# A decoder layer in one kernel: the self attention's rounds in another order

## The diff under test

The list of steps in `self_part` gets another order, and a round more at its end. Within a round:

- `values(e)`, `scaled(e)`, `turned(o)` and `copy_aw(o)` move into the next round, behind its `scores` and `tops` (they stand there as `values(e - 2)`, `turned(o - 2)` and so on).
- the turns of x and o move behind `v` and `q`, and their copies on ACT between the two halves of the exps.
- `weigh(e)` is listed directly behind `exps(e)`, and `evict_q`, the second `scaled`, and `norm_x` or `norm_o` and `stats` stand between the two `weigh`.
- `k` and `wo` are split three quarters to one quarter around `turned(e)`, where they were split in halves.
- `mean_square` and `rms` move from the end of the even round into the odd round, `evict_k` from the end of the even round to the odd round, `add_x` and `store_x` from the end of the odd round into the next even one.
- the cross rounds in the last seven rounds begin a round later, because there is one more.

```diff
-    for w in range(-9, 2 * NB + 3):
+    for w in range(-9, 2 * NB + 4):
         b, odd = divmod(w, 2)
         e, o = 2 * w, 2 * w + 1
         late = b - 2 == NB - 1
         do("scores", w)
+        do("tops", e)
+        do("tops", o)
+        do("values", e - 2)
+        do("scaled", e - 2)
+        do("turned", o - 2)
+        do("copy_aw", o - 2)
         if odd:
             do("load_x", b + 5)
+            do("evict_k", b + 2)
+            do("v", b + 1)
             do("turn_x", b + 4)
+            do("mean_square", b - 1)
+            do("rms", b - 1)
+        else:
+            do("add_x", b - 3)
+            do("store_x", b - 3)
+            do("q", b + 2)
+            do("turn_o", b - 2)
+        if odd and late:
+            do("add_x", b - 2)
+            do("store_x", b - 2)
+        if e >= 4 * NB + 8 - AHEAD:
+            for n in range(2):
+                cross_round(do_cross, 2 * (e - (4 * NB + 8)) + n)
+        do("exps", e)
+        do("weigh", e)
+        if odd:
             do("copy_x", b + 4)
             do("low_xt", b + 4)
         else:
-            do("turn_o", b - 2)
             do("copy_o", b - 2)
             do("low_ot", b - 2)
-        do("tops", e)
-        do("tops", o)
+            do("evict_q", b + 2)
         do("values", o - 2)
         do("scaled", o - 2)
-        if odd:
-            do("v", b + 1)
+        if odd and not late:
             do("wo", b - 2, 0)
-        else:
-            do("q", b + 2)
+        if not odd:
             do("k", b + 2, 0)
             if late:
                 do("wo", b - 2, 0)
-        do("exps", e)
         do("exps", o)
-        do("weigh", e)
-        if not odd:
-            do("evict_q", b + 2)
+        if odd:
+            do("norm_o", b - 1)
+            do("stats", b + 5)
+        else:
+            do("norm_x", b + 4)
+        do("weigh", o)
         do("turned", e)
-        do("weigh", o)
         do("copy_aw", e)
         if odd:
-            do("wo", b - 2, 1)
+            if not late:
+                do("wo", b - 2, 1)
             do("evict_v", b + 1)
-            do("norm_o", b - 1)
         else:
             do("k", b + 2, 1)
             if late:
                 do("wo", b - 2, 1)
             do("other_q", b + 2)
-            do("norm_x", b + 4)
-            do("evict_k", b + 2)
             do("square", b - 1)
-            do("mean_square", b - 1)
-            do("rms", b - 1)
-        do("values", e)
-        do("scaled", e)
-        if e >= 4 * NB + 6 - AHEAD:
+        if o >= 4 * NB + 8 - AHEAD:
             for n in range(2):
-                cross_round(do_cross, 2 * (e - (4 * NB + 6)) + n)
-        do("turned", o)
-        do("copy_aw", o)
-        if odd or late:
-            do("add_x", b - 2)
-            do("store_x", b - 2)
-        if odd:
-            do("stats", b + 5)
-        if o >= 4 * NB + 6 - AHEAD:
-            for n in range(2):
-                cross_round(do_cross, 2 * (o - (4 * NB + 6)) + n)
+                cross_round(do_cross, 2 * (o - (4 * NB + 8)) + n)
...
             def project(bk, w, n, parts):
 
                 p2, h = divmod(n, 2)
-                for i in parts:
-                    for c in range(4):
+                for part in parts:
+                    i, c2 = divmod(part, 2)
+                    for c in (2 * c2, 2 * c2 + 1):
...
-                project(5, 0, n, (0, 1)).then_inc(S["p_q"], 1)
+                project(5, 0, n, (0, 1, 2, 3)).then_inc(S["p_q"], 1)
...
-                    project(6, 1, n, (1,)).then_inc(S["p_k"], 1)
+                    project(6, 1, n, (3,)).then_inc(S["p_k"], 1)
...
-                project(6, 1, n, (0,))
+                project(6, 1, n, (0, 1, 2))
...
-                for c in (2 * half, 2 * half + 1):
+                for c in ((3,) if half else (0, 1, 2)):
```

## The program it belongs to

```
x = x + self_attention(layernorm(x))

q = (x @ Wq) * scaling              # 32 half heads of 16
k =  x @ Wk                         # 32 half heads of 16
v =  x @ Wv                         # 16 heads of 32
aw = softmax(q k^T + causal)        # for each half head
aw = aw[first] - lam * aw[second]   # for each head
attn = aw @ v
attn = attn * rsqrt(mean(attn * attn) + 1e-5) * (1 - lambda_init)
return attn @ Wo
```

## The kernel as it stood

| | before |
|---|---|
| median of 3 runs | 3894.31 us (3889.6 to 3896.97) |
| profiled execution | 3892.88 us, span 3891.0 us |
| PE busy | 3702.6 us, 95% of the span |
| DVE, ACT, POOL busy | 2866.0, 2340.2, 1796.1 us |
| HBM traffic over the span | 158 GB/s |
| granted clock of PE, mean | 0.983 |

### Profiler output for the unedited kernel

How to read it: one execution, slowest core, us unless ns; L and a number is a source line. 1 busy time by engine, 2 the same in 40 slices (tenths; PEclk the granted TensorE clock), 3 DMA queues, 4 the chain that set the end, 5 groups by cost and what they waited for, 6 DMA issues and landing times.

```text
span 3891.0 us, 74126 instructions
## 1 busy us (share of the span) xinstructions
PE 3702.6 (95%) x24778; PEld 2916.7 (75%) x24778; DVE 2866.0 (74%) x5969; ACT 2340.2 (60%) x5418; POOL 1796.1 (46%) x2121
## 2 busy tenths in 40 slices
PE   7999999879999999999899999999999999999999
PEld 6888888634444444444489999999999999999998
DVE  5777777657888888888647777777777777777333
ACT  5777777647777777776625555555555555555221
POOL 2232232234555555555325566665556665655210
PEclk9999999879999999999899999999999999999999
DMA  5000000033334444344237999999999999998421
GB/s 205 23 23 26 26 23 21 20 104 117 117 121 127 123 125 128 117 136 143 67 105 227 265 263 261 266 268 265 267 266 267 267 266 266 266 264 236 158 90 60
DMA packets 290168, 621.37 MB, mean 160 GB/s; under 512 B 70000, under 2 KB 78576, under 8 KB 289664
## 3 DMA queue, kind: packets, MB, share of 16 engines
q1 hardware_dynamic: 224640, 464.01, 36.6%
q0 software_dynamic: 64000, 150.52, 16.1%
q10 hardware_dynamic: 1152, 2.10, 0.1%
HBM read 459.93 MB, written 155.98 MB: 158 GB/s over the span
## 4 chain that ended last, share of the span: by engine, by line
PE 77%; ACT 9%; DVE 8%; issue 3%; SPq 1%; DMA 1%; POOL 0%; ACTq 0%; DVEq 0%; POOLq 0%
PE ps L539 17%; PE ps L541 16%; PE ps L540 16%; PE ps L722 6%; ACT PA L927 5%; PE ps L526 5%; PE ps L683 4%; PE ps L705 4%; PE ps L816 2%; PE ps L842 2%; ACT PX L994 2%; PE ps L566 2%; DVE aw L1230 2%; PE ps L643 2%; DVE WD L1475 1%
## 5 line engine op out<-in xcount | busy, mean ns | idle before, releaser
L539 PE MATMUL ps<-WG,XT 128*128 128x352 f32 x2304 | 766.6, 333 | 8.0 <-DVE XT L1504 5.4
L540 PE MATMUL ps<-WG,XT 128*128 128x352 f32 x2304 | 745.0, 323 | 0.0
L541 PE MATMUL ps<-WG,XT 128*128 128x352 f32 x2304 | 745.0, 323 | 0.0
L994 ACT ACTIVATE PX<-ps 128x1024 f32<-128x1024 f32 x512 | 523.0, 1021 | 263.3 <-PE ps L705 218.0
L1327 DVE TENSOR_REDUCE NM<-ps 128x2 f32<-128x1024 f32 x512 | 622.5, 1219 | 72.0 <-PE ps L683 55.6
L1821 POOL DMA_INDIRECT sum<-YO,TI x224 | 399.4, 1783 | 499.1 <-issue 400.1
L1140 ACT ACTIVATE HS<-ps 128x352 f32<-128x352 f32 x288 | 133.7, 464 | 564.8 <-PE ps L541 518.4
L1468 DVE TENSOR_TENSOR WG<-WL,WG 128x704 fp32r<-128x704 f32 x528 | 450.2, 883 | 26.2 <-ACT WG L1107 26.1
L1510 DVE TENSOR_TENSOR HS<-ps,HS 128x352 f32<-128x352 f32 x288 | 151.0, 524 | 427.5 <-ACT HS L1140 360.7
L539 PEld LDWEIGHTS ps<-WG,XT 128*128 128x128 f32 x2304 | 434.4, 189 | 9.1 <-DVE XT L1504 6.3
L540 PEld LDWEIGHTS ps<-WG,XT 128*128 128x128 f32 x2304 | 434.7, 189 | 0.0
(11 more groups left out here) (275 smaller groups left out, 8516.3 us busy)
## 6 DMA issues: line engine op xcount, KB each, us to landing
WL<-in_w_gate SPq DMA_DIRECT2D x128, 704.0 KB
WL<-in_w_up SPq DMA_DIRECT2D x128, 704.0 KB
DL<-in_w_down SPq DMA_DIRECT2D x128, 512.0 KB
kq_parts<-HL SPq DMA_DIRECT2D x64, 512.0 KB, 3.0
KS<-kq_parts SPq DMA_DIRECT2D x384, 64.0 KB
QS<-kq_parts SPq DMA_DIRECT2D x384, 64.0 KB
DL<-in_w_down SPq DMA_DIRECT2D x128, 192.0 KB
CB<-sum POOLq DMA_DIRECT2D x64, 256.0 KB, 3.0
```

The lines of the kernel that those rows point to most:

```text
L539: pe.matmul(out_, lh(0), rh(0), start=first, stop=False)
L540: pe.matmul(out_, lh(0), rh(1), start=False, stop=False)
L541: return pe.matmul(out_, lh(1), rh(0), start=False, stop=last)
L994: act.activation(PX[:, n % 4, :, :], ps[:, 5 * 512:7 * 512], ACT.Exp, scale=0.25).then_inc(S["a_px"], 1)
```

## Forecast, written ahead of the run

It took the circle scores, exps, weigh(o), turned(o), scores, not PE, to set the 11.28 us round. Savings 10 + 6 + 4 = 20 from 3892.9 gave 3873, and 3874 as median; own range 3866 to 3882, wide range 3843 to 3890.

## On the chip

Faster: a run takes 0.73% less time than it did.

| | before | after |
|---|---|---|
| median | 3892.76 us of 4 runs (3889.6 to 3896.97) | 3863.74 us of 4 runs (3860.26 to 3871.09) |
| profiled execution, span | 3892.88, 3891.0 us | 3862.47, 3860.7 us |
| ratio | | 0.9927, 95% interval 0.9909 to 0.9945 |

A forecast was written before the change was run, and what follows sets the result against it.

The forecast's parts named there:

- two of the rivals: norm_o not held by POOL (3845, chance 0.20); gain eaten by further POOL waits, pair 22.5 (3883, chance 0.18).
- The circle and its removal: Scores, exps, weigh(o), turned(o), scores set 11.28 us; with it opened, PE's own work sets odd rounds at 10.45.
- norm_o late and held: Odd round, DVE: norm_o waits for rms until 9.58, POOL's low_xt adds 1.07, so weigh(o) starts at 12.14, not 10.39.
- Its rival (not held): POOL does not hold norm_o: both rounds near 10.5, pair 21.05, time 3845; chance 0.20.
- The even round: Late weigh(o) delays turned(o-2), tops and exps: even round 11.55; low_ot holding weigh(e)'s fourth product adds 0.26.
- The short POOL steps: POOL's short stats steps beside weigh(o): allowed for by taking 0.4 us a pair from 0.31 to 0.56.
- rms holds weigh(e): Rival: in odd rounds POOL's 2.91 us power holds weigh(e)'s products; pair 23.9, 24 us slower, 3917; chance 0.10.
- Steady stretch: Rounds 5 to 57, 26 pairs: 0.4 us saved per pair, 10 us, bounds 8 to 15.
- Rounds 57 to 62: No low_xt or stats behind rms, so no delay: 64 us for 70.34, 6 us saved.
- Head: Rounds 0 to 4, mostly without rms: 4 us saved, between 0 and 8.
- Tail: Behind the last scores, cross rounds, last wo and store_x keep their order: 0, and 3 either way.
- SP has a round's slack: SP queues only loads and stores of x here, so add_x and store_x half a round later cost nothing.

The follow-up runs named there:

- Experiments 1: Changed kernel with norm_o moved from the odd round into the next even round, behind the first scaled: 3841.68 us, ratio 0.9884 to the kernel before.
- experiment 2: Changed kernel with POOL's part of low_xt placed behind POOL's part of stats of the same round: 3848.26 us, one run.
- experiment 8: Changed kernel with norm_o in the next even round, plus eight loads of x instead of five ahead of the zeros: 3841.13 us, ratio 0.9866 to before.
- experiment 5: Changed kernel with k and wo in halves again and POOL's low_ot held back until weigh(e)'s four products are done: 3870.07 us, one run.
- experiment 3: Changed kernel with POOL's sum of low_xt done twice in a row: 3871.66 us, one run.

## Looking back

### Why the prediction was right, step by step

**The number.** 3863.74 lies within 3843 to 3890, but 2 us below the forecast's own 3866 to 3882. The wide range takes in two of the rivals as well, so the time alone says little of the mechanism; the rounds do.

**The circle and its removal: right.** Odd round 10.45 forecast, 10.52 measured.

**norm_o late and held: right, almost to the hundredth.** Forecast from the start of scores: `norm_o` at 9.58, held 1.07, `weigh(o)` at 12.14. Measured: 9.64 (417.33 - 407.69), 1.08 (1.76 - 0.68), 12.15 (419.84 - 407.69). One held row of before was enough, since its neighbours were the same. Experiments 1 and 2 show it as the cause. Its rival (not held) was priced well too, at 21.05 for the pair and 3845: where `norm_o` was taken out of the way, the pair took 21.02 and the kernel 3841.68.

**The even round:** forecast 11.55, with 0.26 more for `low_ot`; measured 11.50. The hold is there (2.17), but the products are done at 10.15 after scores (406.34 - 396.19) where 10.43 was forecast, and of the 0.26 a wait of 0.17 is what came. I had taken 0.4 us a pair out of 0.31 to 0.56; it was 0.55. The short POOL steps that I allowed for cost nothing: `weigh(o)` beside them takes 1.15.

**rms holds weigh(e): refuted.** The products at 414.64 ran in 1.14 inside the power of 414.03 to 416.94.

**The terms that were mis-sized.** Steady stretch 10 forecast, 18.1 measured: 14.3 from the pairs, and 3.5 from one long round of before, which I had overlooked when I took the 52 rounds in the earlier trace rows as equal. Rounds 57 to 62: 6, measured 4.9, with one round of 14.40 in it at a granted clock of 0.65. Head: 4, a term that I gave without working it out; measured 1.4, where two executions of one kernel differ by 3.9. Tail: 0, measured 6.0, where the same two differ by 10.0. So it can't be told whether the change did any of the tail's 6.0 or how much of the head's gain was lost, and this stays open. The sum of 20 fell 10 us short of the span's 30.3: the steady stretch gave 8 more and the tail 6, which may be chance, and the other two gave 4 less.

**The step that failed: "SP has a round's slack".** In the head, SP also has the zero fills to issue, and the loads of x from block 5 on stand behind them; DMA has a busy share of 0.89 from 40 to 66. `stats`, now ahead of `weigh(o)`, waited 5.51 there (1.08 in the kernel before) and delayed the odd weights, for which PE then waited 4.21:

```profile
65.24 1.12 PE L531 MATMUL ps<-CST,aw 128*128 128x128 f32 x4 [4.21 <-DVE aw L1236]
```

What that cost isn't shown: with the wait of `stats` gone (experiment 8) rounds 0 to 4 are 1.3 shorter, and two executions of one kernel differ by more there.

**What the prediction did not ask:** which part of the change earns the gain. The move alone is 140 us slower; the 3/4 split repairs one POOL hold (18 us of rounds 5 to 57); the later sums cause the other (22 us lost). Which of the other parts lets the move pay stays open.

### What to carry to other kernels

When a step moves, ask which instruction of another engine it releases and what that will run beside: here it was not the length of a 1.3 us sum on POOL that cost 19 us of rounds 5 to 57 (experiment 2), but what it ran beside. A reorder is a bundle; undo its parts one by one, for one part may pay for another's harm. And look for rounds out of the ordinary in a stretch before dividing it by their number.

### What the runs showed of the hardware

A POOL sum of 128x512 holds some DVE instructions and not others: `norm_o` and the products of `weigh` (two inputs from SBUF) by 1.08 and 1.03; `norm_x` (one input, SBUF to SBUF) takes 0.94 instead of 0.53 (experiment 5) and `nb`, of the same kind, 1.32 instead of 0.17 (the kernel before, at 138.24); but `stats` (experiment 3) and `evict_q`, which reads PSUM (experiment 5), keep their 0.68 and 0.75. A sum that starts while `norm_o` still runs is itself longer, 1.60 instead of 1.29 (experiment 3). The Trainium skill ("SBUF — State Buffer", Who interferes with whom) draws this line: two SBUF inputs or a two-port mode meet GpSimd, one input outside these modes does not, and whoever issues first blocks the other. These rows agree for two inputs, for `stats` and for the input from PSUM; for `norm_x` and `nb` they agree if these two ran in a two-port mode, which no row shows. Its wording "for the whole instruction" does not fit the power of `rms`: 2.91 us on record, and products of two SBUF inputs run through the middle of it in 1.14.
